# Order of splits and sums in the down stage, place of six weight-tile splits, and a second raw buffer for down's weights

### What does this kernel compute?

```python
x = x + _L0_ffn_ref(_L0_cond_ref(x, ...), ...)          # convolution, base layer, mixture of experts
# second block
A, Bw = lora_A_w[adapter_ids], lora_B_w[adapter_ids]
z = einsum('bsd,od->bso', x, base_weight) + base_bias
z = z + einsum('bsr,bor->bso', einsum('bsd,brd->bsr', x, A), Bw)
lin = lambda v, w, su, sv: einsum('bsh,oh->bso', v, w * (su @ sv))
x = x + lin(_silu(lin(z, gate...)) * lin(z, up...), down...)
```

### Which lines change?

The splits of the next group's adapters move to steps 3, 15, 28 and 42 (A) and 7 and 29 (B), and the second half of its rows to steps 26 to 33. Down's sums are spread over more steps. The splits of tiles 3 to 5 of a group's first pair move from the pair into the unit stage, on ScalarE and on VectorE. Down's raw weight pairs have two buffers and two semaphores; ScalarE's work on them moves behind tiles 3 and 4 of the pair, and the first part of down's first tiles is loaded ahead of the last pair's store.

```diff
--- before.py
+++ after.py
@@ -69,9 +69,14 @@
 DN_SLOTS = (22, 23, 25, 26, 29, 30, 31)
 NGU = 2 * PAIRS
 
-XT_STEPS = (8, 9, 10, 11, 25, 26, 27, 29)
-AT_STEPS = (14, 19, 32, 38)
-BG_STEPS = (16, 33)
+XT_STEPS = (8, 9, 10, 11, 26, 30, 31, 33)
+AT_STEPS = (3, 15, 28, 42)
+BG_STEPS = (7, 29)
+
+T4_STEP = 12
+R21_STEPS, R12_STEPS = (22, 24), (23, 25)
+R22_STEPS, C22_STEPS = (32, 34), (35, 36)
+C11_STEPS, C21_STEPS = (37, 38), (43, 44)
 
 AT_SLOTS = (25, 26, 28, 30)
 
@@ -198,7 +203,7 @@
         dw_row = place("dw_row", [P, 2, 2, 2 * P], F32R, 194560)
         dw_last = place("dw_last", [P, 2, 2 * P], F32R, 163840)
         dw_comb = place("dw_comb", [P, 4, 2, 2 * P], F32R, 198656)
-        dw_raw = place("dw_raw", [P, 2, DIM], F32, 206848)
+        dw_raw = [place(f"dw_raw{n}", [P, 2, DIM], F32, o) for n, o in ((0, 206848), (1, 157696))]
         s1 = place("s1", [P, 2, TOK], F32, 169984)
         u2 = place("u2", [P, 2, TOK], F32, 174080)
         proj_r = place("proj_r", [P, 2, KD, DIM], F32R, 178176)
@@ -318,7 +323,7 @@
         prod_done = sem("product_done")
         dn_used = sem("down_step_done")
         wd_in = [[sem(f"down_tiles{n}{m}_in") for m in range(len(DN_PARTS))] for n in range(2)]
-        dw_in = sem("down_pair_in")
+        dw_in = [sem(f"down_pair{n}_in") for n in range(2)]
         dw_plain_hi = sem("down_plain_high")
         dw_step = sem("down_combination_step")
         dw_made = sem("down_combinations_made")
@@ -569,11 +574,14 @@
 
             def load_down_pair(p):
 
-                if p:
-                    sp.wait_ge(dw_split, 3 * p)
+                if p >= 2:
+                    sp.wait_ge(dw_split, 3 * (p - 1))
+                elif p:
+                    sp.wait_ge(z_split, 14)
                 else:
                     sp.wait_ge(bg_split, UNITS)
-                sp.dma_start(dw_raw[:], wd_d[2 * p:2 * p + 2].rearrange("c p n -> p c n")).then_inc(dw_in, 16)
+                sp.dma_start(dw_raw[p % 2][:], wd_d[2 * p:2 * p + 2].rearrange("c p n -> p c n")
+                             ).then_inc(dw_in[p % 2], 16)
 
             def store_down_pair(p):
                 sp.wait_ge(dw_split, 3 * (p + 1))
@@ -606,20 +614,25 @@
             for part in range(len(W_PARTS)):
                 load_tiles(0, 0, part)
             load_down_pair(0)
+            load_down_pair(1)
             for g in range(NG):
                 for p in range(PAIRS):
                     for part in range(len(W_PARTS)):
                         if p + 1 < PAIRS:
                             load_tiles(g, p + 1, part)
                         if g == 0 and part == (0 if p else 3):
+                            if p == PAIRS - 1:
+                                sp.wait_ge(dw_out, 80 * (PAIRS - 1))
+                                load_down_tiles(0, 0, 0)
                             store_down_pair(p)
-                            if p + 1 < PAIRS:
-                                load_down_pair(p + 1)
+                            if p + 2 < PAIRS:
+                                load_down_pair(p + 2)
                 if g == 0:
                     sp.wait_ge(dw_out, 80 * PAIRS)
                 for j in range(2):
                     for part in range(len(DN_PARTS)):
-                        load_down_tiles(g, j, part)
+                        if g or j or part:
+                            load_down_tiles(g, j, part)
                 load_res(g, 0)
                 if g + 1 < NG:
                     load_xt(g + 1, 0)
@@ -911,6 +924,8 @@
                 z_high(g, 4)
                 z_copy(g, 1, 1)
                 z_high(g, 5)
+                for q in range(3, PRODS - 1):
+                    w_high(TILES * g + q)
                 z_copy(g, 1, 2)
                 z_copy(g, 1, 3)
                 for n in range(6, len(ZORD)):
@@ -933,12 +948,12 @@
 
             def plain_high(p):
 
-                act.wait_ge(dw_in, 16 * (p + 1))
+                act.wait_ge(dw_in[p % 2], 16 * (p // 2 + 1))
                 wait(act, dw_out, 80 * p)
                 if p == 0:
                     act.wait_ge(z_full, 8)
-                high(dw_row[:, :, 0], dw_raw[:, :, 0:2 * P])
-                high(dw_last[:, 0], dw_raw[:, 1, 2 * P:DIM]).then_inc(dw_plain_hi, 1)
+                high(dw_row[:, :, 0], dw_raw[p % 2][:, :, 0:2 * P])
+                high(dw_last[:, 0], dw_raw[p % 2][:, 1, 2 * P:DIM]).then_inc(dw_plain_hi, 1)
 
             def combined_high(p):
                 act.wait_ge(dw_made, p + 1)
@@ -948,17 +963,17 @@
                 n = PAIRS * g + p
                 q = TILES * g + PRODS * p
                 last = p == PAIRS - 1
-                if g == 0 and p:
-                    plain_high(p)
                 act.wait_ge(prod_done, 14 * n + 2)
                 act.wait_ge(z_split, 14 * (g + 1))
                 wait(act, mul_done, 4 * n - 1)
                 act.activation(s1[:], BA[:], ACT.Copy).then_inc(s1_made, 1)
-                w_high(q + 3)
-                w_high(q + 4)
-                if g == 0 and p:
-                    combined_high(p)
-                w_high(q + 5)
+                if p:
+                    w_high(q + 3)
+                    w_high(q + 4)
+                    if g == 0:
+                        plain_high(p)
+                        combined_high(p)
+                    w_high(q + 5)
                 w_high(q + 6)
                 if last:
                     act_high(g, 0)
@@ -1353,6 +1368,8 @@
                     dve.wait_ge(z_made, 8 * g + 4 + k + 1)
                     dve.tensor_tensor(z32[:, 0, k], z32[:, 1, k], z32[:, 0, k], ALU.subtract).then_inc(zc_made, 1)
                     z_low(g, 4 + k)
+                for q in range(3, PRODS - 1):
+                    w_low(TILES * g + q)
                 for k in range(2):
                     dve.wait_ge(z_made, 8 * g + 6 + k + 1)
                     dve.wait_ge(zc_made, 8 * g + 1 + k)
@@ -1390,10 +1407,11 @@
 
             def split_down_pair(p):
 
-                a11, a21 = dw_raw[:, 0, 0:2 * P], dw_raw[:, 0, 2 * P:DIM]
-                a12, a22 = dw_raw[:, 1, 0:2 * P], dw_raw[:, 1, 2 * P:DIM]
+                raw = dw_raw[p % 2]
+                a11, a21 = raw[:, 0, 0:2 * P], raw[:, 0, 2 * P:DIM]
+                a12, a22 = raw[:, 1, 0:2 * P], raw[:, 1, 2 * P:DIM]
                 c1, c2, c3, c4 = (dw_comb[:, n, 1].bitcast(F32) for n in range(4))
-                dve.wait_ge(dw_in, 16 * (p + 1))
+                dve.wait_ge(dw_in[p % 2], 16 * (p // 2 + 1))
                 wait(dve, dw_out, 80 * p)
                 if p == 0:
                     dve.wait_ge(z_full, 8)
@@ -1402,7 +1420,7 @@
                 dve.wait_ge(dw_step, 2 * p + 1)
                 dve.tensor_tensor(c2, c1, a11, ALU.subtract).then_inc(dw_step, 1)
                 dve.wait_ge(dw_plain_hi, p + 1)
-                low(dw_row[:, :, 1], dw_raw[:, :, 0:2 * P], dw_row[:, :, 0]).then_inc(dw_split, 1)
+                low(dw_row[:, :, 1], raw[:, :, 0:2 * P], dw_row[:, :, 0]).then_inc(dw_split, 1)
                 dve.wait_ge(dw_step, 2 * p + 2)
                 dve.tensor_tensor(c4, a12, c2, ALU.subtract).then_inc(dw_made, 1)
                 low(dw_last[:, 1], a22, dw_last[:, 0]).then_inc(dw_split, 1)
@@ -1413,8 +1431,8 @@
                 n = PAIRS * g + p
                 q = TILES * g + PRODS * p
                 last = p == PAIRS - 1
-                w_low(q + 3)
                 if p:
+                    w_low(q + 3)
                     w_low(q + 4)
                 if g == 0 and p:
                     split_down_pair(p)
@@ -1431,8 +1449,7 @@
                 dve.tensor_tensor(u3[:], u2[:], BC[:], ALU.add).then_inc(u3_made, 1)
                 dve.wait_ge(u3_made, n + 1)
                 dve.tensor_tensor(u3[:], u3[:], BD[:], ALU.add).then_inc(c22_made, 1)
-                for i in range(6 if p else 4, 7):
-                    w_low(q + i)
+                w_low(q + 6)
                 dve.wait_ge(prod_done, 14 * n + 10)
                 multiply(g, p, 0, 2, g11[:], BA[:, 1])
                 if not last:
@@ -1467,37 +1484,39 @@
                         dve.wait_ge(t2_made, n + 1)
                         dve.tensor_tensor(hidden(g, 0, 0, i), hidden(g, 1, 1, i), t2s[:, i], ALU.subtract
                                           ).then_inc(t1_made, 1)
-                    if 3 * PAIRS <= i < 4 * PAIRS:
-                        p = i - 3 * PAIRS
+                    if T4_STEP <= i < T4_STEP + PAIRS:
+                        p = i - T4_STEP
                         dve.wait_ge(act_split, STEPS * g + 2 * PAIRS + p + 1)
                         dve.tensor_tensor(t2s[:, p], hidden(g, 1, 0, p), t2s[:, p], ALU.subtract).then_inc(t4_made, 1)
                     if i == 3 * PAIRS:
                         dve.wait_ge(d1_copied, g + 1)
                         dve.wait_ge(dn_used, STEPS * g + 3 * PAIRS)
                         dve.tensor_tensor(u2d[:], u2d[:], BB[:], ALU.add).then_inc(d2_made, 1)
-                    if i in (3 * PAIRS + 1, 3 * PAIRS + 2):
```

(21 more changed lines are left out.)

### Where does the old version spend its time?

The page is one execution under the profiler, slowest core; times in us unless marked ns, Lnnn a source line. Parts: engine busy times, 40 slices in busy tenths (PEclk is TensorE's granted clock), DMA queues, the critical chain, the costliest instruction groups (busy, mean ns, idle before and its releaser), DMA issues.

```text
span 1364.3 us, 15413 instructions
## 1 busy us (share of the span) xinstructions
PE 1219.5 (89%) x5664; PEld 1008.1 (74%) x5664; DVE 932.3 (68%) x1475; ACT 504.9 (37%) x873; POOL 214.8 (16%) x221
## 2 busy tenths in 40 slices
PE   0799999998899988789999887899998898999998
PEld 0588888876688776677887766778876576888776
DVE  8676766646699868356777683567786736677776
ACT  2322222335344444252343442533334325333343
POOL 5143255000000223120000241200003400000000
PEclk9799999999899998898999988989999988999999
DMA  9567788741456694312334843133357420233563
GB/s 293 192 190 248 251 274 260 240 159 47 167 200 232 228 352 135 128 31 70 102 99 153 288 134 128 31 87 91 96 183 262 153 101 27 82 100 94 168 220 137
DMA packets 120109, 219.41 MB, mean 161 GB/s; under 512 B 11233, under 2 KB 61537, under 8 KB 114274
## 3 DMA queue, kind: packets, MB, share of 16 engines
q1 hardware_dynamic: 114658, 210.02, 47.0%
q0 software_dynamic: 5376, 8.40, 2.0%
HBM read 172.08 MB, written 46.30 MB: 160 GB/s over the span
## 4 chain that ended last, share of the span: by engine, by line
PE 70%; DVE 17%; issue 5%; DMA 3%; ACT 3%; POOL 2%; SPq 0%; DVEq 0%; ACTq 0%
PE bank_d L1527 17%; PE bank_c L1527 17%; PE bank_a L1527 17%; PE bank_b L1527 8%; PE ps_base L1527 6%; PE ps_conv L1527 3%; DVE act_r L1012 2%; DMA xa<-in_x_t 2%; POOL low_raw L704 2%; DVE t2s L1473 1%; DVE z_r L1012 1%; PE ps_ag L1569 1%; DVE res L1331 1%; DMA low_raw<-in_lora_a,ia_u 1%; DVE xt_r L1248 1%
## 5 line engine op out<-in xcount | busy, mean ns | idle before, releaser
L704 POOL DMA_INDIRECT low_raw<-in_lora_a,ia_u x96 | 97.6, 1017 | 635.5 <-DVE at_r L1012 363.1
L1527 PE MATMUL bank_c<-z_r,w_r 128*128 128x512 f32 x672 | 169.5, 403 | 17.9 <-DVE w_r L1012 17.4
L1527 PE MATMUL bank_a<-z_r,w_r 128*128 128x512 f32 x672 | 171.3, 406 | 12.7 <-DVE w_r L1012 12.7
L1527 PEld LDWEIGHTS bank_c<-z_r,w_r 128*128 128x128 f32 x672 | 131.0, 196 | 48.9 <-DVE w_r L1012 19.5
L1527 PEld LDWEIGHTS bank_a<-z_r,w_r 128*128 128x128 f32 x672 | 131.7, 197 | 42.6 <-DVE w_r L1012 14.7
L1527 PE MATMUL bank_d<-z_r,w_r 128*128 128x512 f32 x672 | 161.5, 389 | 0.8 <-DVE u L1451 0.8
L1527 PEld LDWEIGHTS bank_d<-z_r,w_r 128*128 128x128 f32 x672 | 126.0, 188 | 27.4 <-issue 1.2
L1012 DVE TENSOR_TENSOR w_r<-w_r 128x512 fp32r<-128x512 f32 x196 | 130.9, 685 | 13.0 <-ACT w_r L747 12.9
L747 ACT ACTIVATE act_r<-act 128x512 fp32r<-128x512 f32 x140 | 86.1, 627 | 97.7 <-PE bank_a L1527 38.5
L1012 DVE TENSOR_TENSOR act_r<-act,act_r 128x512 fp32r<-128x512 f32 x140 | 95.1, 688 | 36.6 <-ACT act_r L747 35.4
L747 ACT ACTIVATE w_r<-w_r 128x512 fp32r<-128x512 f32 x196 | 110.5, 620 | 5.4 <-DMA w_r<-gate_up_scratch 5.4
(11 more groups left out here) (247 smaller groups left out, 1931.0 us busy)
## 6 DMA issues: line engine op xcount, KB each, us to landing
w_r<-gate_up_scratch SPq DMA_DIRECT2D x84, 512.0 KB, 3.7
wdn<-down_split_scratch SPq DMA_DIRECT2D x28, 1024.0 KB, 5.4
wdn<-down_split_scratch SPq DMA_DIRECT2D x28, 768.0 KB, 4.5
toep<-kernel_scratch SPq DMA_DIRECT2D x32, 512.0 KB, 4.3
xa<-in_x_t SPq DMA_DIRECT2D x8, 1024.0 KB, 9.5
x_scratch<-x1t SPq DMA_DIRECT2D x8, 1024.0 KB, 7.0
res<-x_scratch SPq DMA_DIRECT2D x8, 1024.0 KB, 5.6
out_x<-res SPq DMA_DIRECT2D x8, 1024.0 KB, 4.9
```

The source lines that it names most:

```text
L704: pool.indirect_dma_start(dst, None, t["lora_a"], bass.IndirectOffsetOnAxis(ap=ia_u[:, sample:sample + 1], axis=0)).then_inc(a_in if g els ...
L1527: last = pe.matmul(out, wk[a], xk[b], start=start and n == 0, stop=stop and n == total - 1, skip_group_check=more)
```

### How fast was the old version?

| | before |
|---|---|
| median of 3 runs | 1366.23 us (1365.56 to 1368.78) |
| profiled execution: time, span | 1366.09 us, 1364.3 us |
| mean granted TensorE clock | 0.957 of full |
| TensorE busy | 1219.5 us (89%) |
| VectorE busy | 932.3 us (68%) |
| ScalarE busy | 504.9 us (37%) |
| GpSimd busy | 214.8 us (16%) |
| chain that ended last | TensorE 70%, VectorE 17%, issue 5%, DMA 3%, ScalarE 3%, GpSimd 2% |

### Faster or slower?

Run time went down by 7.6%.

The kernel takes 1262.57 us (1261.47 to 1265.03, median of 4 runs) against 1366.88 us before (also 4 runs), a ratio of 0.924 with a 95% interval of 0.922 to 0.926: 104 us faster, and faster than the forecast range. From the profile page of the kernel after: its span, TensorE's busy row and the granted clock by slices.

The account below looks back on a forecast made before the run. The prediction took TensorE to bound the kernel. Its terms, 49 + 32 + 5 + 1 = 87 us off 1366, gave 1279 us, range 1266 to 1302.

Parts of the forecast that it names:

- the pauses in the down stage come from the gathers, and the new distances hide them: Down stages of three groups: a gather needs 13.4 us, old distances hide 7 to 8; 16.4 us less each.
- VectorE's work, 57.3 us, is only moved and fits: Second group's down stage: VectorE's 57.3 us fits in 68 with little slack; stage put at 71.5 us.
- the first pair's loss of 10.6 us a group, of which 2.5 stay: First pair of each group: earlier splits of tiles 3 to 5 give 8 us, in four groups 32 us.
- The z chain: First pair of each group: splitting tiles 3 to 5 earlier holds this chain about 2 us.
- 5 us from the second raw buffer and 1 us from the early load: First group's second pair gets back about 5 us; loading down's first tiles earlier gives about 1 us.
- 16 to 19 us of cover: Down stage: new distances of 12 to 14 steps, 1.36 us each, hide 16 to 19 us.
- The counter-case: VectorE late throughout, four gathers waited for, z chain stalling TensorE each group: near 1372 us; chance of slower 0.02.
- 49 us from the down stages and 38 from the pairs: Down stages of three groups 49 us; the pairs' terms 32, 5 and 1 us.

### Why the forecast had the mechanism right and the size too small

**The main cause.** The changed kernel runs 1262.6 us against 1366.9, and the largest part of that is the place of the next group's adapter splits in the down stage. A gather of one unit's adapters (eight indirect DMAs) was readable 12.8 to 17.6 us after the GpSimd instruction that begins it, and that starts only when the last content of its raw buffer is split. At 1.36 us a step of the down stage, the 5 steps that the old kernel left between that split and the reader hid 6.8 us of it. ScalarE stood in its program order behind the gather, VectorE and TensorE behind ScalarE: two pauses of about 7 and 8 us in each of three stages, and a granted clock of 0.90 over the stage behind them. With only these splits put back into the changed kernel it took 1320.0 us, 57.5 us more; with only these splits moved in the old kernel it took 1321.3 us, 46 us less. Gathers that fetch only half the samples, with the splits at the old steps, shrank the pauses from 6.8 and 8.4 to 3.8 and 3.5 us, and one split 6 steps early in the changed kernel brought a pause of 6.7 us and 31 us back. Distance in steps and length of the gather are thus both shown to be the cause. The rest of the gain is the earlier splits of three weight tiles (39.5 us when put back) and VectorE's sums and row splits spread over more steps (18.8 us when put back, the two together).

**Point by point.**

- *The forecast: the pauses in the down stage come from the gathers, and the new distances hide them.* Right. It gave 16.4 us for each of three stages. The adapter splits alone gave 15.6, 15.9 and 14.2 us.
- *The forecast: VectorE's work, 57.3 us, is only moved and fits, so the stage takes 71.5 us, 3.5 above the last group's 68.* This is the step that failed, a term sized by the sum of busy time where the distribution counted. The sums and row splits at their old steps put VectorE at 22.6 us of work in 24.0 us, and TensorE lost 5 us in those 14 steps. With them spread the same 14 steps took 19.1 us. Putting the sums back alone cost 18.8 us in all. The forecast gave this part of the change no gain. Over the same window group 2's stage measured 67.0 us where 71.5 was forecast, less even than the 68.0 us of the last group, whose sums were crowded as well.
- *The last group's down stage left out of the sum.* It prepares no group, but its sums were crowded too: 73.2 us before, 69.5 after, 3.7 us. With the sums put back it took 73.1 us, and in four of the five profiled runs with them spread 71.0 to 71.1. So 2 us are the sums'. The other 1.6 us are clock and no merit of the change: over the stage's first 11.6 us the changed kernel's profiled execution was granted 1.00, the old kernel 0.85, and the changed one with the adapter splits put back, whose last stage took 71.1 us, 0.85 too.
- *The forecast: the first pair's loss of 10.6 us a group, of which 2.5 stay, from the waits for weight tiles and the clock behind them.* Right, and slightly low: groups 2 to 4 gave 9.7, 8.5 and 10.0 us where 8 was forecast. Putting these splits back cost 39.5 us. The z chain (the splits of the operands z, which now stand behind the earlier tile splits) holds TensorE for 1.1 to 1.2 us a group: in group 2 ScalarE's copy of the first bank, which waits for the last z split, starts 11.1 us after the group's first product where it started at 9.5.
- *The forecast: 5 us from the second raw buffer and 1 us from the early load.* The pairs of group 1 were still 6.1 us shorter than before with the tile splits put back. Of these, 2.5 us are a wait for down's first tiles ahead of the down stage, gone with the early load. But two steps into the stage TensorE now waits 2.8 us for VectorE's split, where group 1 had no such wait before, so by the traces the early load mostly moved a wait. That leaves about 3.6 us for the raw buffers and their order, not run apart: the second pair had a wait of 3.6 us for a tile split, with twelve matmuls in 5.5 us behind it, and has now one of 3.0 us for a sum of VectorE, with twelve in 3.0 us behind it.
- *The forecast of 16 to 19 us of cover (12 to 14 steps) against 13.4 us of gather.* The conclusion held; the slack did not. In the changed kernel the second gather was read 16.7 us after its start and the fourth 17.5 us after the B gather ahead of it, and TensorE still waited 1.2 and 1.0 us for them. For the fourth the distance was misread: it stands in GpSimd's order behind a B gather that waits for the B split one step later, so the cover is 13 steps, 17.7 us, and not 14 (in the old kernel 5, and not 6). The new distances are just enough.
- *The counter-case: all four gathers waited for, the z chain stalling every group, 1372 us in the end.* Only two of four gathers were waited for in group 2's stage, and with the z chain these waits came to 1.0 to 1.2 us each, against pauses of 6.8 and 8.0 us gone.

**The sum.** The forecast had 49 us from the down stages and 38 from the pairs. Measured: 63.0 and 42.9 us, less 1.3 us ahead of the first group. So 14.0 of the missing 17.6 us lie in the down stages: 10.3 in the three that prepare a group and 3.7 in the last. The direction was forecast with good reason; the low end of the range, 1266 us, left VectorE's crowding no price.

**The parts do not add.** Adapter splits put back 57.5, sums 18.8, tiles 39.5 and about 6 us for the raw buffers make 122 us, more than the 104 gained. The reason lies in the down stage. Group 2's took 92.9 us before, 91.3 with the sums alone spread there, 77.0 with the adapters alone moved and 72.2 with both. While TensorE pauses for a gather it hardly matters how VectorE's sums lie; once the pauses are gone they set the pace.

**The clock.** A third of the gain, 35 us, is matmuls that take less time at the same count; the mean granted clock went from 0.957 to 0.989. Behind a pause of 6.7 us twelve matmuls took 5.4 us, which is the lower of the two clock levels; in full stretches twelve start 2.72 us apart, 0.227 us each. The Trainium skill, page "TensorE: Matmul & The Clock Gate", section "What's actually happening", says that the throttled clock is the default, 1.2 of 2.4 GHz, and that activity releases it; these rows agree, with the granted clock of group 2's down stage going from 0.90 with two long pauses to 1.00 without them. For back-to-back matmuls of 512 columns at full clock the Trainium skill, page "TensorE: Matmul & The Clock Gate", section "Wait — 56ns, not 53.3ns?", gives 215.7 ns, which is under the 227 ns measured here, each with a weight load of its own.

### What carries over to other kernels?

When an engine's in-order program holds the reader of a gather, count the distance from the instruction that frees the buffer to that reader in units of the bottleneck's step, and compare it with the time from issue to read, taken in the busy kernel and not in the paused one. Price moved work by the fullest stretch and not by the stage's sum, and look at it again after the large pause is gone, as the smaller limit shows only then. Count the clock behind each pause of TensorE as well, and apply the same reading to the last group, even where it lacks the work that is moved.

### What did the runs show of the hardware?

- The same gather of eight indirect DMAs was read 13.4 us after its first instruction in the old kernel and 16.7 us after it in the changed one. Issuing took alike, 9.6 and 9.1 us from the first to the last; 3.9 and 7.7 us passed behind the last. Over the whole gather the DMA engines were busier in the old kernel (0.94 against 0.75), behind its last instruction in the changed one (0.95 against 0.67): there four loads of SyncE were issued within 2.6 us around that instruction, which in the old kernel had been issued 3 to 6 us ahead of the gather's start. No run moved the loads alone, so that they are the cause is argued only. The Trainium skill, page "DMA: Bandwidth & Descriptors", section "SWDGE vs HWDGE vs iDMA", says that DMAs issued by software and by hardware feed different queues of a DMA engine, which serves them in turn; that would have this effect, but here it was not tried by itself.
- Half the indirect DMAs took 3.0 of 12.8 us off the second gather and 4.9 of 13.8 us off the fourth. Issue is 1.25 us for each, but the read comes 3.9 us behind the last issue of the second gather with eight and 5.9 us behind it with four.
- TensorE's clock after a short pause varied: behind the same wait of 2.36 us at the head of a down stage, thirty matmuls took 7.1 us in group 2 of the changed kernel and 8.7 us in group 3; in the old kernel it was the other way round, 8.7 and 7.1 us.
